# Weight loads and fills of three stages issued inside the norms ahead of them

## The chip, the cores and the metric

The kernel runs on one core of one Trainium2 chip. The metric is the device time of one execution in microseconds, the median of several runs. The engines are TensorE (PE), VectorE (DVE), ScalarE (ACT), GpSimd (POOL) and SyncE (SP); SP issues nearly all DMAs of this kernel, and a DMA's issue takes time on SP's instruction queue (SPq in the rows).

## What is computed

A small vision tower over 4 pictures of 64 channels: 2048 of 4096 tokens are kept and a class token is put ahead (2049 tokens each), then two blocks. The part that matters here is the first block:

```python
h = h + _L0_attn_ref(_layernorm(h), Wqkv, bqkv, W0, b0)      # 8 heads of 64
h = h + _L0_ffn_ref(_layernorm(h), ln1_w, ln2_w, wq, wk, wv, wo, router_w, w1, w2, w3)

def _L0_ffn_ref(x, ...):
    h = _rmsnorm(x, ln1_w)
    # grouped attention: 4 query heads, 2 key heads of 16, with rotation, causal
    x = x + y @ wo.T
    flat = _rmsnorm(x, ln2_w).reshape(-1, Cx)
    # 8 experts, the best two of each token by a softmax router
    for e in range(NE):
        hh = silu(flat @ w1[e].T) * (flat @ w3[e].T)
        out = out + weights[:, e:e+1] * (hh @ w2[e].T)
    return x + out
```

The second block (a spectral filter and a tree of experts) isn't touched by the change.

## The kernel before

The activations are kept channel-first, 64 rows of 4 x 2049 columns, in scratch tensors in HBM (h0, x_att, h1, x_ln, x_rms, x_mid, x_moe, ...). The program is a row of stages: select, norm n0, attention (`stage_attn`), norm n1, grouped attention (`stage_gqa`), norm n3, experts (`stage_moe`), norm n4 and so on. A stage opens a `Room`, which hands out SBUF, PSUM and semaphores, runs one block in which each engine has its own instruction list, and closes with the clearing of its semaphores and a barrier of all engines. So no instruction of a stage starts before the stage ahead has ended, and a stage ends only when its stores have landed (`sp.wait_ge(stored, ...)` is SP's last line).

A norm (`stage_norm`) loads its input in 12 DMAs on SP (two halves of six column pieces, line 445; the constants and the norm weight come after the first piece, lines 447 and 450), forms means and variances on TensorE with squares from GpSimd (line 488), takes the inverse roots on ScalarE, scales on VectorE (lines 517 and 520), and stores each piece in two DMAs as soon as it is scaled (line 457). n0 and n1 make a layer norm, n1 also an rms norm from that (x_ln first, x_rms second), n3 an rms norm.

At the head of the attention SP loads the weights W (line 657) and the first batch's x_att (xqk, line 659), the bias row and the constants C (lines 660, 661), then, once VectorE has zeroed two tiles, eight slices of W0 (line 666), b0 (bo, line 667), the values xv (line 668) and the residual hr (line 669). ScalarE waits for `w_loaded` (W, bias row, C) and permutes W into Wp and the bias into Bp with 16 copies (lines 874, 875); TensorE then turns Bp (line 752), waits for xqk (`staged` at 64) and projects the first head pair in six pieces (line 776). Each piece leaves PSUM in two halves, one by ScalarE (lines 886, 889), one by VectorE (lines 967, 970), and the next piece waits for both. VectorE waits for `loaded` (the eight W0 slices and bo) before its first half. When all pieces are out, SP swaps halves of q and k between partitions, and the scores begin (line 858).

At the head of the grouped attention SP loads C, the three projection weights (wall, lines 1197 to 1199), three tiles of x_rms (xs, line 1206), the rotation table rt (121 rows of 3264 words, line 1217), then, when GpSimd has zeroed woin, wo (woin, line 1219), and two tiles of x_ln (xlb). GpSimd has five memsets (lines 1244 to 1248). All engines wait for one semaphore, `loaded`, at 96, that is for all six weight transfers; then come two transposes (lines 1265, 1266), four copies on ScalarE and the projection of the first tile (line 1275).

At the head of the experts SP loads C, two copies of the router (rin), the two halves of f that the router needs (moe_fs, lines 1561, 1562), then, after two memsets on GpSimd (lines 1616, 1617), sixteen slices of the expert weights (in13 by lines 1567 to 1570, twice, in2 by lines 1573 to 1576, twice), the other two quarters of f (lines 1577, 1578) and residuals. TensorE turns the router, waits for f, forms the logits in 136 products (line 1642), and only then waits for the expert weights and turns them (line 1646), while VectorE picks the best two experts.

Of the kernel before, what the change touches and what calls it, by code (L numbers as in the profile page):

```python
# [387 lines left out]
def stage_norm(nc, name, h_in, outs, consts, kinds, weights):  # L388
# [8 lines left out]
    with ExitStack() as ctx:  # L397
# [42 lines left out]
        with nc.Block() as block:  # L440
            @block.sync
            def _(sp):
                for j, (c0, c1) in enumerate(cols):
                    for side in range(2):
                        sp.dma_start(T[0][64 * side:64 * side + 64, c0:c1], h_in[:, 2 * side * N + c0:2 * side * N + c1]).then_inc(loaded[j], 16)
                    if j == 0:
                        sp.dma_start(mean[:, :], consts[:, 128 * MEAN64:128 * MEAN64 + 128]).then_inc(small_loaded, 16)
                        for i, wt in enumerate(weights):
                            for side in range(2):
                                sp.dma_start(w[64 * side:64 * side + 64, i:i + 1], wt.rearrange("(p a) -> p a", a=1)).then_inc(small_loaded, 16)  # L450
                for k, out in enumerate(outs):
# [24 lines left out]
            def _(pool):  # L476
                pool.wait_ge(padded, 1)
# [57 lines left out]
def stage_attn(nc, h_in, xn, wqkv, bqkv, w0, b0, consts, h_out):  # L535
# [15 lines left out]
    with ExitStack() as ctx:  # L551
        r = Room(nc, ctx, "att")
        W = r.sb("W", [128, 3 * 512])
        Wp = r.sb("Wp", [128, HP, 3, 2, 64])
        W0 = r.sb("W0", [128, HP, 2, 64])
        Brow = r.sb("Brow", [3, 512])
# [20 lines left out]
        C = r.sb("C", [128, 8 * 128])  # L577
# [12 lines left out]

        names = ("loaded w_loaded zeroed_dve zeroed_pool permuted wt_turned wt_out mixed mixed_out staged side_done side_out half_out swapped "
                 "prod_ready scores_ready max_ready exp_done joined diff_ready weights_ready at_ready gathered turned y_ready "
                 "resid stored").split()
        S = {n: r.sem(n) for n in names}
# [57 lines left out]
        with nc.Block() as block:  # L652
            @block.sync
            def _(sp):
                for half in range(2):
                    p = slice(64 * half, 64 * half + 64)
                    sp.dma_start(W[p, :], wqkv).then_inc(S["w_loaded"], 16)
                    for kind in range(2):
                        sp.dma_start(xqk[p, kind, 0, :], xsv[:, kind, 0, :]).then_inc(S["staged"], 16)
                sp.dma_start(Brow[:, :], bqkv.rearrange("(c n) -> c n", c=3)).then_inc(S["w_loaded"], 16)  # L660
                sp.dma_start(C[:, :], consts).then_inc(S["w_loaded"], 16)
                w0v = w0.rearrange("(q hp h) o -> hp h q o", hp=HP, h=2)
                sp.wait_ge(S["zeroed_dve"], 2)
                for hp in range(HP):
# [3 lines left out]
                sp.dma_start(xv[0:64, 0, PAD:PAD + M3], xsv[:, 2, 0, :]).then_inc(S["staged"], 16)  # L668
# [79 lines left out]
            def _(pe):  # L748
# [5 lines left out]
                pe.wait_ge(S["staged"], 64)  # L754
# [305 lines left out]
def stage_gqa(nc, xl, xr, wq, wk, wv, wo, rope, consts, x_out):  # L1060
# [58 lines left out]
    with ExitStack() as ctx:  # L1119
        r = Room(nc, ctx, "gqa")  # L1120
        C = r.sb("C", [128, 8 * 128])
        eyeb = r.sb("eyeb", [128, 128], BF16)
        maskb = r.sb("maskb", [128, 2, 128], BF16)
        wall = r.sb("wall", [128, 64])
        woin = r.sb("woin", [64, H, 32])
# [4 lines left out]
        rt = r.sb("rt", [T, 2, NT, 96])  # L1130
# [9 lines left out]
        TQ = r.sb("TQ", [T, 2, 4, H, 128], BF16)  # L1140
        TK = r.sb("TK", [T, 2, 4, KV, 128], BF16)
# [5 lines left out]
        TM = r.sb("TM", [T, 2, 4, H, 32], BF16)  # L1147
# [7 lines left out]
        names = ("loaded init wts_turned wts_out projected roped v_out parted q_copied k_copied turned turned_out scored maxed dch "  # L1155
                 "m_split m_turned m_out scored_t exped weighted sums_out spread y_scaled y_mixed x_ready").split()
        S = {n: r.sem(n) for n in names}
# [3 lines left out]
        NI, NLOAD = 5, 16 * 6  # L1161
# [31 lines left out]
        with nc.Block() as block:  # L1193
            @block.sync
            def _(sp):
                sp.dma_start(C[:, :], consts).then_inc(S["loaded"], 16)
                sp.dma_start(wall[0:64, :], wq).then_inc(S["loaded"], 16)
                sp.dma_start(wall[64:96, :], wk).then_inc(S["loaded"], 16)
                sp.dma_start(wall[96:128, :], wv).then_inc(S["loaded"], 16)

# [16 lines left out]
                sp.dma_start(rt[:, :, :, :].rearrange("p a t k -> p (a t k)"), rope).then_inc(S["loaded"], 16)  # L1217
                sp.wait_ge(S["init"], 1)
                sp.dma_start(woin[:, :, 0:16], wo.rearrange("o (h d) -> o h d", h=H)).then_inc(S["loaded"], 16)
# [15 lines left out]
            def _(pool):  # L1235
                n = 0

                def first(ins):
                    nonlocal n
                    n += 1  # L1240
                    ins.then_inc(S["init"], 1)
                    pool.wait_ge(S["init"], n)
                tk = TK[:, :, :, :, :].rearrange("p a t h k -> p (a t h) k")
                first(nc.gpsimd.memset(woin[:, :, :], 0.0))
                first(nc.gpsimd.memset(TQ[:, :, :, :, :].rearrange("p a t h k -> p (a t h) k")[:, :, 96:128], 0.0))
                first(nc.gpsimd.memset(tk[:, :, 96:99], 1.0))
                first(nc.gpsimd.memset(tk[:, :, 99:128], 0.0))
                first(nc.gpsimd.memset(TM[:, :, :, :, :], 0.0))
                assert n == NI
# [250 lines left out]
def stage_moe(nc, h_in, xp, f, router_w, w1, w2, w3, wd, consts, h_out):  # L1500
# [8 lines left out]
    with ExitStack() as ctx:  # L1509
        r = Room(nc, ctx, "moe")  # L1510
        C = r.sb("C", [128, 8 * 128])
        in13 = r.sb("in13", [128, NPAIR, 3, 128])
        in2 = r.sb("in2", [128, 2, 3, 128])
        rin = r.sb("rin", [E, 2, 64])
# [1243 lines left out]
```

## Time and profile before

| what | us |
|---|---|
| median of 3 runs (4072.52 to 4079.02) | 4077.76 |
| profiled execution, whole | 4077.61 |
| profiled execution, span from first to last instruction | 4075.8 |
| head of the attention, 271 to 314 | 43 |
| head of the grouped attention, 1785 to 1817 | 32 |
| head of the experts, 2625 to 2691 | 66 |
| norms n0, n1, n3 (235 to 271, 1733 to 1785, 2595 to 2625) | 36, 52, 30 |

All times in rows count from the span's start. A timeline row gives its start, its length, engine, line and operation, what it writes and reads, how many instructions are merged, and in brackets the idle time of its engine just before and what ended it. A row of SPq is the issue of a DMA, not its transfer; issue to landing is in the rows of the DMA view. A row of the windows gives the busy time of each engine in a stretch, the granted clock of TensorE (1.00 is 2.4 GHz, 0.50 is 1.2 GHz), the mean busy share of the 16 DMA engines and what they moved.

### The profile page before, as it was taken

Reading aid. Unit: us, or ns where it says so; the run is one execution under the profiler, and the core shown is the slowest. Engines: PE = TensorE matmul, PEld = TensorE weight load, DVE = VectorE, ACT = ScalarE, POOL = GpSimd, SP = SyncE. Lnnn points to the kernel's source line nnn. Section 1 sums busy time; section 2 is a strip of 40 time slices with the busy share of each in tenths; the row PEclk is TensorE's granted clock in tenths of the full one; section 3 lists DMA queues with packets and bytes.
Section 4 is the critical chain, followed back from the end, with each engine's and each line's share of the span. In section 5 each row is a group of like instructions: output and inputs, shape, how many; then the busy total and the mean of one; then the engine's idle time right before and its main releaser. Section 6 shows DMA issues by size and latency. Waiting matters only on the chain. (4 is left out here: it accounts for less than half of the span.)

```text
span 4075.8 us, 59841 instructions
## 1 busy us (share of the span) xinstructions
PE 3207.7 (79%) x21944; PEld 1563.4 (38%) x21945; DVE 2685.6 (66%) x4528; ACT 2264.3 (56%) x4775; POOL 702.4 (17%) x696
## 2 busy tenths in 40 slices
PE   7549999999999999747787888569977997443385
PEld 5323333333333333223344443322325775333253
DVE  1538999999999999748787877134432333346396
ACT  1138999999899999744565555423332330111243
POOL 1220111111111111120000000034420001102554
PEclk7559999999999999968898989679987899766698
DMA  2042001201100110030000000333323122630112
GB/s 47 1 98 44 21 21 32 50 21 30 32 21 21 42 32 21 6 92 8 6 13 8 11 5 9 86 79 75 74 63 81 35 49 47 146 80 20 33 31 61
DMA packets 114669, 168.36 MB, mean 41 GB/s; under 512 B 67635, under 2 KB 92596, under 8 KB 106444
## 3 DMA queue, kind: packets, MB, share of 16 engines
q1 hardware_dynamic: 99764, 153.24, 16.7%
q0 software_dynamic: 5248, 5.71, 0.5%
q10 hardware_dynamic: 9393, 5.88, 0.5%
q8 instruction: 167, 2.74, 0.3%
q14 instruction: 97, 0.79, 0.1%
HBM read 86.55 MB, written 40.19 MB: 31 GB/s over the span
## 5 line engine op out<-in xcount | busy, mean ns | idle before, releaser
L1020 DVE TENSOR_REDUCE att_NM<-att_ring 121x1 f32<-121x1024 f32 x1088 | 1255.0, 1221 | 85.2 <-PE att_ring L860 84.4
L940 ACT ACTIVATE att_ring<-att_ring,att_NM 121x1024 f32<-121x1024 f32 x1088 | 1186.1, 1090 | 67.7 <-DVE att_NM L1020 64.1
L858 PE MATMUL att_ring<-att_q,att_k 64*121 64x512 f32 x2176 | 1142.5, 628 | 67.0 <-ACT att_ring L940 41.0
L860 PE MATMUL att_ring<-att_q,att_k 64*121 64x512 f32 x2176 | 1142.5, 628 | 0.0
L858 PEld LDWEIGHTS att_ring<-att_q,att_k 64*121 64x121 f32 x2176 | 330.3, 180 | 770.9 <-ACT att_ring L940 608.4
L1394 ACT ACTIVATE gqa_PT<-gqa_ring 121x484 f32<-121x484 f32 (+3 forms) x912 | 360.5, 451 | 203.2 <-PE gqa_ring L1321 136.3
L1438 DVE TENSOR_REDUCE gqa_NM<-gqa_ring 121x1 f32<-121x484 f32 (+1 forms) x720 | 375.3, 580 | 120.7 <-PE gqa_ring L1298 80.3
L860 PEld LDWEIGHTS att_ring<-att_q,att_k 64*121 64x121 f32 x2176 | 330.3, 180 | 0.0
L1321 PE MATMUL gqa_ring<-gqa_QS,gqa_KS 128*121 128x484 bf16 (+3 forms) x912 | 273.9, 332 | 36.0 <-ACT gqa_PT L1394 23.1
L1298 PE MATMUL gqa_ring<-gqa_KS,gqa_QS 128*121 128x484 bf16 (+1 forms) x720 | 253.4, 377 | 41.3 <-ACT gqa_PT L1394 19.2
L1778 DVE TENSOR_TENSOR moe_hh<-moe_sg,moe_p 128x484 f32<-128x484 f32 x204 | 134.4, 659 | 199.9 <-ACT moe_sg L1715 199.9
L1715 ACT ACTIVATE moe_sg<-moe_p 128x484 f32<-128x484 f32 x204 | 117.3, 575 | 218.2 <-PE moe_p L1672 218.2
L1672 PE MATMUL moe_p<-moe_fs,moe_W 64*64 64x484 f32 (+1 forms) x544 | 218.4, 610 | 18.7 <-POOL moe_xw L1625 18.7
L1673 PE MATMUL moe_p<-moe_xw,moe_W 64*64 64x484 f32 (+1 forms) x544 | 218.3, 609 | 0.0
L940 ACT ACTIVATION_READ_ACCUMULATOR att_ring<-att_ring,att_NM 121x1 f32 x1088 | 211.9, 195 | 0.0
L1335 PE MATMUL gqa_pA<-gqa_PT,gqa_V 121*32 121x484 f32 (+3 forms) x1824 | 185.8, 483 | 5.5 <-DVE gqa_YT L1472 4.9
L1321 PEld LDWEIGHTS gqa_ring<-gqa_QS,gqa_KS 128*121 128x121 bf16 x912 | 123.9, 146 | 163.0 <-ACT gqa_PT L1394 71.1
L717 POOL TENSOR_TENSOR att_pr<-att_q,att_k 128x2049 f32<-128x2049 f32 x16 | 72.2, 4512 | 606.9 <-PE att_ring L834 576.5
L726 POOL TENSOR_TENSOR att_WV<-att_VW,att_at 121x2176 f32<-121x2176 f32 x16 | 61.3, 3834 | 634.7 <-DVE att_at L998 574.2
L1298 PEld LDWEIGHTS gqa_ring<-gqa_KS,gqa_QS 128*121 128x121 bf16 x720 | 103.3, 147 | 120.4 <-ACT gqa_PT L1394 37.9
L2587 ACT ACTIVATE tree_pq<-tree_pL,tree_xt 128x64 f32<-128x64 f32 x384 | 89.4, 316 | 108.0 <-DVE tree_both L2699 105.4
L1257 POOL COPY gqa_TK<-gqa_PB 121x128 bf16<-121x128 bf16 (+1 forms) x120 | 27.6, 278 | 696.2 <-DVE gqa_PB L1433 696.1
(454 smaller groups left out, 4858.6 us busy)
## 6 DMA issues: line engine op xcount, KB each, us to landing
moe_xw<-route_weights SPq DMA_DIRECT2D x17, 968.0 KB, 7.2
att_k<-att_k SPq DMA_DIRECT2D x32, 512.2 KB, 7.0
att_q<-att_q SPq DMA_DIRECT2D x32, 512.2 KB, 8.3
n_T<-h SPq DMA_DIRECT2D x40, 192.0 KB, 4.3
by_freq<-stu_Yf SPq DMA_DIRECT2D x32, 160.0 KB
stu_YT<-by_freq SPq DMA_DIRECT2D x8, 640.0 KB, 5.4
moe_fs<-x_moe SPq DMA_DIRECT2D x4, 1028.5 KB, 10.7
sel_X<-in_x SPq DMA_DIRECT2D x4, 1024.0 KB
```

What stands on the lines that cost most here:

```text
L858: nc.tensor.matmul(to[0:TT, 0:512], lo[0:64, par, TT * t:TT * t + TT], mlo[0:64, par, CK * ck:CK * ck + 512], start=True, stop=True)
L860: nc.tensor.matmul(to[0:TT, 512:1024], hi[64:128, par, TT * t:TT * t + TT], mhi[64:128, par, CK * ck + 512:CK * ck + 1024], start=True, st ...
L940: nc.scalar.activation(to[0:TT, :], to[0:TT, :], ACT.Exp, bias=NM[0:TT, turn % 2, g, ck:ck + 1], accum_out=SS[0:TT, turn % 2, g, ck:ck + 1 ...
L1020: nc.vector.tensor_reduce(NM[0:TT, turn % 2, g, ck:ck + 1], slot("score", turn, n)[0:TT, :], AX.X, ALU.max, negate=True).then_inc(S["max_r ...
L1298: ins = nc.tensor.matmul(to[0:T, 0:T * k], QS[:, par, h, T * t:T * t + T], KS[:, par, h // 2, GW * kg:GW * kg + T * k], start=True, stop=n ...
L1321: ins = nc.tensor.matmul(to[0:T, 0:T * k], KS[:, par, h // 2, T * s:T * s + T], QS[:, par, h, T * t0:T * (t0 + k)], start=True, stop=(s != ...
L1335: nc.tensor.matmul(pA[32 * i:32 * i + 32, o:o + T * k], V1[:, par, s, i // 2, :], PT[:, H * (n % QUADS) + i, 0:T * k], start=(s == 0), sto ...
L1394: nc.scalar.activation(PT[:, i % (QUADS * H), 0:T * k], bank("scores", n, h)[0:T, 0:T * k], ACT.Exp).then_inc(S["exped"], 1)
L1438: nc.vector.tensor_reduce(NM[:, u % 2, h, t % 4, kg:kg + 1], bank("maximum", n, 0)[0:T, 0:T * k], AX.X, ALU.max, negate=True).then_inc(S[" ...
L1672: nc.tensor.matmul(p1[cols, n % 3, 0:MC], W13[lo, g, cols], fs[lo, MC * i:MC * i + MC], start=True, stop=True).then_inc(S["up1"], 1)
L1673: nc.tensor.matmul(p3[cols, n % 3, 0:MC], W13[hi, g, cols], xw[hi, i % 3, :, e, :], start=True, stop=True).then_inc(S["up3"], 1)
L1778: nc.vector.tensor_tensor(hh[:, n % 4, :], sg[:, n % 3, :], p3[:, n % 3, 0:MC], ALU.mult).then_inc(S["hid_ready"], 1)
```

## The change

`stage_norm` takes two functions more: `next_loads`, which SP calls after the norm's last load and before its first store, and `next_fills`, which GpSimd calls at the head of its block, ahead of the squares. The attention, the grouped attention and the experts now open their own Room first, take the tiles and semaphores that the early steps need, and call their norm from inside; the rest of their tiles is taken when the norm has given its own back. Moved into the norms are:

- n0: both halves of W, the bias row and C of the attention (4 DMAs). In the attention xv is now issued ahead of the W0 slices, and TensorE's wait before the projections covers xv as well (`staged` at 80 instead of 64).
- n1: C, the three projection weights, wo and the rotation table (6 DMAs), and the five memsets on GpSimd. SP waits in between for the first memset.
- n3: C, two router copies and the sixteen slices of expert weights (19 DMAs), and the two memsets on GpSimd. SP waits in between for the memsets.

```diff
-def stage_norm(nc, name, h_in, outs, consts, kinds, weights):
+def stage_norm(nc, name, h_in, outs, consts, kinds, weights, next_loads=None, next_fills=None):
...
+                if next_loads:
+                    next_loads(sp)
                 for k, out in enumerate(outs):
                     for j, (c0, c1) in enumerate(cols):
                         sp.wait_ge(scaled, NC * k + min(2 * j + 2, NC))
...
             def _(pool):
+                if next_fills:
+                    next_fills(pool)
                 pool.wait_ge(padded, 1)
...
+        stage_norm(nc, "n0", h_in, [xn], consts, ["ln"], [], next_loads=early_loads)
...
                 sp.wait_ge(S["zeroed_dve"], 2)
+                sp.dma_start(xv[0:64, 0, PAD:PAD + M3], xsv[:, 2, 0, :]).then_inc(S["staged"], 16)
                 for hp in range(HP):
                     for h in range(2):
                         sp.dma_start(W0[64 * h:64 * h + 64, hp, h, :], w0v[hp, h]).then_inc(S["loaded"], 16)
                 sp.dma_start(bo[:, :], b0.rearrange("(p a) -> p a", a=1)).then_inc(S["loaded"], 16)
-                sp.dma_start(xv[0:64, 0, PAD:PAD + M3], xsv[:, 2, 0, :]).then_inc(S["staged"], 16)
...
-                pe.wait_ge(S["staged"], 64)
+                pe.wait_ge(S["staged"], 80)
...
+        stage_norm(nc, "n1", h_in, [xl, xr], consts, ["ln", "rms"], [norm_w], next_loads=early_loads, next_fills=early_fills)
...
+        stage_norm(nc, "n3", xp[:, 0:B * N], [f], consts, ["rms"], [norm_w], next_loads=early_loads, next_fills=early_fills)
```

SP at the head of the attention, before (att_W is W at line 657 and W0 at line 666, att_xqk and att_xv are the first batch's input):

```order
L657 DMA att_W<-in_L_attn_Wqkv 64x1536
L659 DMA att_xqk<-x_att 64x683 x2
L657 DMA att_W<-in_L_attn_Wqkv 64x1536
L659 DMA att_xqk<-x_att 64x683 x2
L660 DMA att_Brow<-in_L_attn_bqkv 3x512
L661 DMA att_C<-in_consts 128x1024
L666 DMA att_W<-in_L_attn_W 64x64 x8
L667 DMA att_bo<-in_L_attn_b 64x1
L668 DMA att_xv<-x_att 64x683
L669 DMA att_hr<-h 64x2049
```

SP from the last loads of n0 to the head of the attention, now (the branches are the stage's end and start):

```order
L445 DMA n_T<-h 64x258 x2
L568 DMA att_W<-in_L_attn_Wqkv 64x1536 x2
L569 DMA att_Brow<-in_L_attn_bqkv 3x512
L570 DMA att_C<-in_consts 128x1024
L459 DMA x_att<-n_T 64x768 x10
L459 DMA x_att<-n_T 64x258 x2
L440 UNCONDITIONAL_BRANCH
L666 UNCONDITIONAL_BRANCH
L671 DMA att_xqk<-x_att 64x683 x4
L674 DMA att_xv<-x_att 64x683
L677 DMA att_W<-in_L_attn_W 64x64 x8
L678 DMA att_bo<-in_L_attn_b 64x1
```

The four weight issues stand ahead of n0's stores, and bo has behind the stage's start four xqk, xv and eight W0 issues ahead of it.

GpSimd around n1 and the head of the grouped attention, before:

```order
L488 TENSOR_TENSOR n_SQ<-n_T 128x384 x22
L440 UNCONDITIONAL_BRANCH
L60 ISA
L1234 UNCONDITIONAL_BRANCH
L1244 MEMSET gqa_woin 64x128
L1245 MEMSET gqa_TQ 121x32x32
L1246 MEMSET gqa_TK 121x16x3
L1247 MEMSET gqa_TK 121x16x29
L1248 MEMSET gqa_TM 121x1024
```

Now the five memsets stand ahead of n1's squares:

```order
L1146 MEMSET gqa_woin 64x128
L1148 MEMSET gqa_TQ 121x32x32
L1150 MEMSET gqa_TK 121x16x3
L1152 MEMSET gqa_TK 121x16x29
L1154 MEMSET gqa_TM 121x1024
L492 TENSOR_TENSOR n_SQ<-n_T 128x384 x22
```

SP from n3's stores to the head of the experts, before:

```order
L457 DMA x_moe<-n_T 64x768 x10
L457 DMA x_moe<-n_T 64x258
L457 DMA x_moe<-n_T 64x290
L440 UNCONDITIONAL_BRANCH
L1556 UNCONDITIONAL_BRANCH
L1558 DMA moe_C<-in_consts 128x1024
L1560 DMA moe_rin<-in_L_ffn_router_w 8x64 x2
L1561 DMA moe_fs<-x_moe 64x4114
L1562 DMA moe_fs<-x_moe 64x4114
L1567 DMA moe_in<-in_L_ffn_w 128x4x64
```

The same place now, from the last of the sixteen expert slices on (the other fifteen, the two router copies and C stand directly ahead of it, behind n3's loads):

```order
L1558 DMA moe_in<-in_L_ffn_w 64x2x42
L459 DMA x_moe<-n_T 64x768 x10
L459 DMA x_moe<-n_T 64x258
L459 DMA x_moe<-n_T 64x290
L440 UNCONDITIONAL_BRANCH
L1599 UNCONDITIONAL_BRANCH
L1601 DMA moe_fs<-x_moe 64x4114
L1602 DMA moe_fs<-x_moe 64x4114
L1603 DMA moe_fs<-x_moe 64x4114
L1604 DMA moe_fs<-x_moe 64x4114
```

All nineteen weight issues stand ahead of the stores of n3, and all four quarters of f come directly behind the stage's start.

## Rows read from the trace of the kernel before

**Rows 1.** Timeline, head of the attention: start, us, engine, line, operation, [idle before].
```profile
271.08 0.49 SPq L657 DMA_DIRECT2D att_W<-in_L_attn_Wqkv  x1
...
271.63 1.23 SPq L659 DMA_DIRECT2D att_xqk<-x_att  x2
272.09 1.62 DVE L951 MEMSET att_xv<- 65x1878 f32 x1 [0.34 <-issue]
...
275.76 4.95 SPq L666 DMA_DIRECT2D att_W<-in_L_attn_W  x8
280.76 0.58 SPq L667 DMA_DIRECT2D att_bo<-in_L_attn_b  x1
...
281.99 1.06 ACT L874 COPY att_Wp<-att_W 128x128 f32<-128x128 f32 x3 [16.48 <-DMA att_C<-in_consts]
...
287.84 1.51 PE L776 MATMUL att_ring<-att_xqk,att_Wp 64*128 64x342 f32 x4
...
289.51 0.57 DVE L967 TENSOR_SCALAR att_q<-att_ring,att_bq 128x341 f32<-128x341 f32 x1 [14.03 <-PE att_ring L776]
```

**Rows 2.** Timeline, head of the grouped attention.
```profile
1785.24 0.35 SPq L1196 DMA_DIRECT2D gqa_C<-in_consts  x1
...
1787.30 0.95 POOL L1248 MEMSET gqa_TM<- 121x1024 bf16 x1
...
1803.30 0.30 ACT L1353 CAST gqa_eyeb<-gqa_C 128x128 bf16<-128x128 f32 x1 [23.85 <-DMA gqa_woin<-in_L_ffn_wo]
...
1804.49 2.06 PE L1275 MATMUL gqa_ring<-gqa_wT,gqa_xs 64*121 64x128 f32 x8 [0.46 <-ACT gqa_woT L1357]
```

**Rows 3.** Timeline, SP in n3 and SP and PE at the head of the experts.
```profile
2598.22 6.35 SPq L445 DMA_DIRECT2D n_T<-x_mid  x10
...
2611.03 11.27 SPq L457 DMA_DIRECT2D x_moe<-n_T  x12
...
2624.99 0.36 SPq L1558 DMA_DIRECT2D moe_C<-in_consts  x1
...
2626.39 0.47 SPq L1561 DMA_DIRECT2D moe_fs<-x_moe  x1
...
2639.93 13.99 PE L1642 MATMUL moe_po<-moe_RW,moe_fs 64*121 64x8 f32 x136 [10.69 <-DMA moe_fs<-x_moe]
...
2645.80 0.60 SPq L1577 DMA_DIRECT2D moe_fs<-x_moe  x1
```

**Rows 4.** Timeline, SP in n1: last ten loads, stores of x_ln, of x_rms.
```profile
1736.48 6.35 SPq L445 DMA_DIRECT2D n_T<-h  x10
...
1753.61 14.38 SPq L457 DMA_DIRECT2D x_ln<-n_T  x12
...
1771.48 11.27 SPq L457 DMA_DIRECT2D x_rms<-n_T  x12
```

**Rows 5.** DMA issues of the whole span: count, KB each, median us to landing.
```profile
att_xqk<-x_att SPq DMA_DIRECT2D x16, 170.8 KB, 5.3
...
gqa_xs<-x_rms SPq DMA_DIRECT2D x16, 121.0 KB, 2.6
...
n_w<-in_L_ffn_ln_w SPq DMA_DIRECT2D x4, 0.2 KB, 2.3
```

**Rows 6.** Windows of 1 us: five engines' busy time, PEclk, DMA share, GB/s.
```profile
1799.00:1800.00 1.00, 0.00 (x0) 0.00 (x0) 0.00 (x0) 0.00 (x0) 0.00 (x0) 0.50 0.68 144
...
2627.00:2628.00 1.00, 0.00 (x0) 0.00 (x0) 0.00 (x0) 0.00 (x0) 0.00 (x0) 0.50 1.06 344
...
2640.00:2641.00 1.00, 1.00 (x12) 1.00 (x12) 0.00 (x0) 0.00 (x0) 0.00 (x0) 0.50 1.36 215
```

**Rows 7.** Windows of the grouped attention: PE, PEld, DVE, ACT, POOL, PEclk, DMA, GB/s.
```profile
1817.00:2595.00 778.00, 636.93 (x4654) 324.36 (x4653) 576.09 (x1242) 431.69 (x1159) 26.06 (x114) 0.89 0.03 8
...
1920.00:1930.00 10.00, 7.94 (x37) 3.08 (x36) 8.27 (x14) 4.08 (x8) 0.00 (x0) 0.83 0.10 26
...
2110.00:2120.00 10.00, 9.49 (x44) 4.09 (x45) 8.26 (x16) 4.41 (x9) 0.00 (x0) 0.83 0.10 25
```

## What I predict, and why

> **What bounds the kernel now.** The stages run one after another, with a barrier between them, so each stage's start is a piece of the critical path of its own. I read the timeline at the head of the three stages that the change touches, then the queue of the sync engine (SP) in the norms ahead of them, then the DMA windows, because the change moves transfers and nothing else of weight. The reader is to see three waits.
>
> At the head of the first attention ScalarE does nothing until the last weight transfer has landed: its first copy stands at 281.99 with 16.48 us of idle time put down to att_C, 10.91 us after the stage's first DMA at 271.08 [rows 1]. The first projection follows 5.85 us later, at 287.84, and VectorE takes its half of the first piece at 289.51 [rows 1].
>
> At the head of the grouped attention TensorE, ScalarE and VectorE all wait for gqa_woin, the last of the six weight transfers, which stands behind the big rope table: 1803.30 against a stage start of 1785.24, and the first projection at 1804.49 [rows 2].
>
> At the head of the experts the router waits for f itself (moe_fs), not for weights: 2639.93, 14.94 us after the start at 2624.99 [rows 3]. The expert weights come behind it in the queue, the last is issued by 2645.80 [rows 3], while the router's products run. They are hidden already.
>
> Between the last load and the first store of a norm SP issues nothing: in n1 from 1742.83 (1736.48 + 6.35) to 1753.61, in n3 from 2604.57 (2598.22 + 6.35) to 2611.03 [rows 3, 4]. That is the room the change uses.
>
> **The change, attention.** It takes four DMAs out of the stage's queue and puts them into n0's gap: four issues of 0.62 us are 2.5 us, which fit in a gap like n1's 10.8 us [rows 1, 4]. So the weights are there when the stage starts, and ScalarE's ten microseconds fall away. But the whole 10.91 us isn't won, since something else is late next. VectorE waits for `loaded`, that is for eight W0 slices and b0, before it takes its half of the first piece, and these are still issued inside the stage. Their new place: four xqk issues from 271.08 at 0.62 us each end at 273.6; xv now stands next and waits for its memset, which ends at 273.71 (272.09 + 1.62) [rows 1]; xv's own issue brings it to 274.4, eight W0 issues (4.95 us [rows 1]) to 279.4, and b0 starts there, where it started at 280.76 [rows 1]. A transfer of 64 single words takes 2.3 us from issue to landing [rows 5]: 281.7. TensorE is earlier than that: the copies end 5.85 us after 271.1, at about 277.0; xv issued at 273.75 lands after the 5.3 us that an xqk slice takes under load [rows 5], 279.1, so the added wait for 80 instead of 64 costs at most 2 us there, and behind it stand only the projections; their first piece is ready 1.67 us later (289.51 - 287.84), at 280.7 at the latest, a microsecond before b0. So VectorE starts at 281.7 instead of 289.51: **-7.8 us**. All pieces and the head swap hang on this one by engine waits, so they move with it. Bounds: -10.9 if b0 were early, -6 if b0 takes 4.1 us.
>
> **The change, grouped attention.** Six DMAs go into n1's gap, some 3.8 us of issues at 0.635 us each (6.35 / 10) in a gap of 10.8 us [rows 4]. The five memsets on GpSimd, which end 3.0 us after the stage start now (1787.30 + 0.95 - 1785.24 [rows 2]), go to the head of n1's GpSimd block; there the first square needs a loaded and centred tile whose load is only issued as the norm begins, so I cost them at nothing; without that cover they would cost 3.0 us at most. The transfers are about 2.15 MB by their shapes (1.58 MB of it rope). At 144 GB/s, the rate while rope was in flight [rows 6], they need 15 us from the end of the loads, so the first half of x_ln's stores can be late by several microseconds. That costs nothing: nobody waits for x_ln before n1's end, and the last stores of n1, x_rms, are issued only from 1771.48 [rows 4]. In the stage itself the first DMA is now the first xs tile; it lands 2.6 us after issue [rows 5], at 1787.8, and the small transposes and copies of 1.19 us (1804.49 - 1803.30 [rows 2]) fit in that time. So the first projection moves from 1804.49 to 1787.8: **-16.7 us**, bounds -15.5 (the tile takes 3.8 us) and -17.3 (2.0 us).
>
> **The change, experts.** Here nineteen DMAs (constants, two router copies, sixteen expert slices) are put in front of n3's stores. At 0.635 us they take 12.1 us from 2604.57 and end at 2616.6, where the first store was ready at 2611.03 [rows 3]. The stores no longer wait for data then and are bound by issue, 12 x 0.635 = 7.6 us: the last is out at 2624.3 instead of 2622.30 (2611.03 + 11.27 [rows 3]), a loss of 2.0 us. The other end: in before the same DMAs with two moe_fs issues among them took 20.8 us (2624.99 to 2645.80 [rows 3]), since SP was held while 2.1 MB of moe_fs lay ahead; 19.7 us without those two would end the stores at 2631.9, a loss of 9.6 us. Ahead now lie only the last loads and 0.5 MB of constants, so I take a value near the low end, **+2.6 us**. In return moe_fs is issued at the stage's start, 1.40 us earlier (2626.39 - 2624.99 [rows 3]), and the constants, 0.52 MB or 1.5 us at 344 GB/s [rows 6], no longer lie ahead of it. By queue order the later of the two governs: **-1.5 us**, at most -2.9. The two memsets on GpSimd are hidden in n3 as in n1. Experts together **+1.1 us**, bounds -0.9 and +8.2.
>
> Expert slices of 256-byte rows moved at 215 GB/s with the DMA share at 1.36, against 344 GB/s at 1.06 for the 4 KB rows of the constants [rows 6]. The Trainium skill ("DMA: Bandwidth & Descriptors", Specifications) says that transfers below 512 B miss the line rate; the trace agrees in direction. If by that page the slices ran at half of 344, an estimate of 0.8 us more for their 0.7 MB, the experts' term would read +1.9.
>
> **Sum.** -7.8 - 16.7 + 1.1 = -23.4 us. The profiled execution took 4077.61 us (span 4075.8), a tenth of a microsecond from the median of 4077.76: **4054.2 us**.
>
> **Rivals.**
> Held queue. SP is held in n3 as it was in the experts' stage: +9.6 instead of +2.6, 4061.2 us. For it: the 20.8 us [rows 3]; against it: a quarter of the bytes ahead.
> Attention whole. b0 lands before VectorE needs it and ScalarE's copies alone set the pace: -10.9 instead of -7.8, 4051.1 us. Against it: the issue count above.
> Moved, not hidden. The weights lie ahead of the norms' stores and push each norm's end back by their own transfer time, so the change doesn't do what it says. 1.32, 2.15 and 1.57 MB are 5.04 MB, at 215 GB/s [rows 6] 23.4 us back, of 26.0 us won (7.8 + 16.7 + 1.5): 4075.0 us, no change. Against it: the gaps of 10.8 and 6.5 us without issues [rows 3, 4], and the slack of x_ln. The Trainium skill (same page, Queues, rings and completion order) says that one DMA engine consumes its descriptors in ring order, which is the mechanism of this rival; no row here shows a store right behind a weight.
> Grouped attention at the lower clock. Its 778 us hold 637 us of TensorE at a mean granted clock of 0.89 [rows 7], so some 171 us (2 x 0.11 x 778) lie at the lower of the two levels. If the earlier start changed the gaps so that it lay there longer, each microsecond would cost half of one, times the busy share of 0.82: 0.41. 57 us more undo the gain, 77 us more make the kernel slower by 0.2%, and twice the 171 us give 4054.2 + 70 = 4124 us. Against it: the clock dips alike in each of the four batches, 0.83 at 1920 and again 190 us later at 2110 [rows 7], so it follows the stage's own gaps, which keep their order.
>
> **How the numbers follow.** Forecast 0.70; held queue 0.12; attention whole 0.08; moved, not hidden 0.06; lower clock 0.04. A measurement of this kernel can tell 0.2%, or 8.2 us, from no change. The first three are faster by more than that: 0.90; same 0.06; slower 0.04. Low end: -10.9 - 17.3 - 0.9 = -29.1, or 4048.5, less 3 for the spread of the runs (4072.5 to 4079.0): 4045. High end: -6 - 15.5 + 8.2 = -13.3, or 4064.3, and 1 for the spread: 4065. That leaves out the last two cases.
>
> **What would show it.** In the changed kernel ScalarE's first weight copy should stand within a microsecond of the attention's first DMA, and VectorE's first piece some 10.6 us after it, released by b0 if the profile names it; a piece at 8 us would mean that b0 wasn't binding. The grouped attention's first projection should stand 2.6 us after its first DMA, released by gqa_xs. n1 should keep its length; n3 should be longer by 2 to 3 us with SP issuing without a gap from loads to stores, and the router should start some 13.4 us after the experts' first DMA. The prediction is wrong if n0 or n1 get longer, if SP's issues in n3 take much over 12 us, or if the grouped attention's length or clock differ from before.

## The result, and the profile after

The changed kernel takes 4053.6 us (median of 5 runs, 4045.7 to 4059.6) against 4076.5 us for the kernel before beside it (5 runs, 4072.5 to 4079.0): ratio 0.9945, 95% interval 0.993 to 0.996. The forecast was 4054.2 us. Its profiled execution took 4053.81 us, with a span of 4052.0 us and a mean granted clock of 0.876, the same mean as before.

One profiled execution can mislead by several microseconds in stretches that nobody touched. So the table gives each stretch in three profiled executions of the kernel before (the one shown ahead, and two that were taken beside the experiments) and in two of the changed kernel. A head runs from the stage's first DMA to the instruction named.

| stretch, us | before, three executions | changed, two executions | forecast | measured, means |
|---|---|---|---|---|
| n0 | 35.8, 35.5, 36.6 | 35.8, 35.5 | 0 | -0.3 |
| attention, to the first score product | 42.7, 42.7, 43.5 | 35.9, 34.9 | -7.8 | -7.6 |
| n1 | 51.7, 51.9, 51.7 | 51.7, 51.4 | 0 | -0.2 |
| grouped attention, to the first projection | 19.2, 18.8, 19.0 | 2.6, 2.6 | -16.7 | -16.4 |
| grouped attention, the rest | 790.8, 791.1, 786.2 | 785.5, 785.4 | 0 | see below |
| n3 | 29.7, 29.7, 29.2 | 30.6, 31.0 | +2.6 | +1.2 |
| experts, to the router | 14.9, 14.8, 14.8 | 12.8, 13.0 | -1.5 | -2.0 |
| first up product to the end | 1385.1, 1387.3, 1391.1 | 1391.4, 1386.5 | 0 | see below |

The three heads and n3 together give -7.6 - 16.4 + 1.2 - 2.0 = -24.8 us, the forecast -23.4, the two medians -22.9.

Timeline of the changed kernel, head of the attention (start, us, engine, line, operation, [idle before]):

```profile
270.78 3.43 SPq L671 DMA_DIRECT2D att_xqk<-x_att  x4
270.80 1.06 ACT L884 COPY att_Wp<-att_W 128x128 f32<-128x128 f32 x3 [5.78 <-PEq L61]
...
274.25 0.59 SPq L674 DMA_DIRECT2D att_xv<-x_att  x1
...
274.89 5.07 SPq L677 DMA_DIRECT2D att_W<-in_L_attn_W  x8
...
277.59 1.51 PE L786 MATMUL att_ring<-att_xqk,att_Wp 64*128 64x342 f32 x4 [0.86 <-DMA att_xv<-x_att]
...
280.01 0.59 SPq L678 DMA_DIRECT2D att_bo<-in_L_attn_b  x1
...
282.40 0.57 DVE L977 TENSOR_SCALAR att_q<-att_ring,att_bq 128x341 f32<-128x341 f32 x1 [7.22 <-DMA att_bo<-in_L_attn_b]
283.12 1.51 PE L786 MATMUL att_ring<-att_xqk,att_Wp 64*128 64x342 f32 x4 [4.02 <-DVE att_q L977]
...
306.63 1.18 PE L868 MATMUL att_ring<-att_q,att_k 64*121 64x512 f32 x1 [5.31 <-DMA att_q<-att_q]
```

ScalarE copies weights 0.02 us after the stage's first DMA, where it waited 10.91 us before [rows 1]. VectorE now waits for b0, as forecast: issued at 280.01, used at 282.40. TensorE's second projection can't start until VectorE's half is out, so b0 holds the chain; TensorE had its first projection done 3.3 us earlier (277.59 + 1.51).

GpSimd's fills and SP's queue in n1, and the head of the grouped attention:

```profile
1726.27 0.20 POOL L1146 MEMSET gqa_woin<- 64x128 f32 x1 [12.99 <-POOLq L61]
...
1728.31 0.95 POOL L1154 MEMSET gqa_TM<- 121x1024 bf16 x1
...
1735.59 0.59 SPq L1159 DMA_DIRECT2D gqa_C<-in_consts  x1
...
1738.47 0.55 SPq L1165 DMA_DIRECT2D gqa_rt<-in_rope  x1
1746.41 14.36 SPq L459 DMA_DIRECT2D x_ln<-n_T  x12
1764.27 11.27 SPq L459 DMA_DIRECT2D x_rms<-n_T  x12
1777.99 1.74 SPq L1238 DMA_DIRECT2D gqa_xs<-x_rms  x3
...
1780.63 1.60 PE L1290 MATMUL gqa_ring<-gqa_wT,gqa_xs 64*121 64x128 f32 x6 [1.74 <-DMA gqa_xs<-x_rms]
```

The six issues fill 3.4 of the 10.9 us between loads and stores. x_ln's first store is issued 20.15 us after n1's first DMA (1726.26), where it was issued 20.06 us after it (1753.61 [rows 4] less 1733.55), and the twelve issues take 14.36 us where they took 14.38 [rows 4]. An issue isn't the transfer, though. By the DMA packets in the trace the table's rows move until 1749.9, and the first six x_ln stores, issued behind them, have their last packet 26.6 us after n1's first DMA instead of 25.8. Nobody waits for it, as the prediction said. The first projection is released by gqa_xs and no longer behind the wait for woin [rows 2].

n3 and the head of the experts, SP and TensorE:

```profile
2575.50 0.59 SPq L1542 DMA_DIRECT2D moe_C<-in_consts  x1
...
2576.85 0.41 SPq L1549 DMA_DIRECT2D moe_in<-in_L_ffn_w  x1
...
2585.71 0.61 SPq L1558 DMA_DIRECT2D moe_in<-in_L_ffn_w  x1
2586.37 7.71 SPq L459 DMA_DIRECT2D x_moe<-n_T  x12
2596.71 0.46 SPq L1601 DMA_DIRECT2D moe_fs<-x_moe  x1
2597.23 1.47 SPq L1602 DMA_DIRECT2D moe_fs<-x_moe  x1
...
2600.02 0.60 SPq L1611 DMA_DIRECT2D moe_hx<-h  x1
...
2609.50 14.00 PE L1666 MATMUL moe_po<-moe_RW,moe_fs 64*121 64x8 f32 x136 [12.50 <-DMA moe_fs<-x_moe]
```

SP issues from the loads to the last store with no gap longer than 0.34 us. The stores, which took 11.27 us while they waited for data [rows 3], now take 7.71 and wait for nothing.

### The profile page after: what moved, and what is told of

Its sections match the earlier page's. It is cut to its first block and busy times, and to the rows that moved or that the text cites. A ratio compares the mean times of both kernels' runs of the same rounds, so it can differ in the third digit from the quotient of the medians.

```text
span 4052.0 us, 59841 instructions
## 1 busy us (share of the span) xinstructions
PE 3210.9 (79%) x21944; PEld 1563.8 (39%) x21945; DVE 2684.9 (66%) x4528; ACT 2261.2 (56%) x4775; POOL 701.3 (17%) x696
## 3 DMA queue, kind: packets, MB, share of 16 engines
q1 hardware_dynamic: 99764, 153.24, 16.7%
q10 hardware_dynamic: 9393, 5.88, 0.5%
## 5 line engine op out<-in xcount | busy, mean ns | idle before, releaser
L1336 PE MATMUL gqa_ring<-gqa_QS,gqa_KS 128*121 128x484 bf16 (+3 forms) x912 | 270.8, 327 | 35.9 <-ACT gqa_PT L1409 23.1
L1313 PE MATMUL gqa_ring<-gqa_KS,gqa_QS 128*121 128x484 bf16 (+1 forms) x720 | 253.1, 376 | 41.3 <-ACT gqa_PT L1409 19.2
L1696 PE MATMUL moe_p<-moe_fs,moe_W 64*64 64x484 f32 (+1 forms) x544 | 219.3, 611 | 19.1 <-POOL moe_xw L1649 19.1
```

The source lines that it names most:

```text
L1313: ins = nc.tensor.matmul(to[0:T, 0:T * k], QS[:, par, h, T * t:T * t + T], KS[:, par, h // 2, GW * kg:GW * kg + T * k], start=True, stop=n ...
L1336: ins = nc.tensor.matmul(to[0:T, 0:T * k], KS[:, par, h // 2, T * s:T * s + T], QS[:, par, h, T * t0:T * (t0 + k)], start=True, stop=(s != ...
L1696: nc.tensor.matmul(p1[cols, n % 3, 0:MC], W13[lo, g, cols], fs[lo, MC * i:MC * i + MC], start=True, stop=True).then_inc(S["up1"], 1)
```

## The experiments

All edits but the first group's are made to the changed kernel. Ratios are to the kernel before on the same chip, with 95% intervals.

**One part at a time, and the whole again.** In `att_only` two of the three stages and their norms are as before, in `gqa_only` and `moe_only` likewise; the edit is to leave the other two parts of the diff out.

> The changed n0 and attention, with n1, grouped attention, n3 and experts as before. Theory (each part acts at its own stage's head and nowhere else): start of the attention to its first score product 35.9 us as with the whole change (42.7 before), grouped attention's head 19.2 us and experts' head 14.9 us as before; kernel some 6.8 us under before, ratio 0.998. Rival (the loads are moved, not hidden): n0 longer than 35.8 us by 2 to 6 us, ratio 1.000. On the grouped attention's length from its first projection to n3's first DMA, 790.8 before and 785.5 with the whole change: if it is chance of the granted clock in the last 20 us, it can read 790.8 or 785.5 here; if the earlier weights of the grouped attention cause it, it is 790.8 here.

> The changed n1 and grouped attention, the other two stages and their norms as before. Theory: n1 51.7 us, stage start to first projection 2.6 us instead of 19.2, kernel 16.6 us under before, ratio 0.996. Rival (moved, not hidden): n1 longer by up to 10 us, the 2.15 MB at 215 GB/s, ratio 0.998. The length from first projection to n3's first DMA: 785.5 if the earlier weights cause the shorter end, 785.5 or 790.8 if it is chance of the clock.

> The changed n3 and experts, the other stages as before. Theory: n3 30.5 us instead of 29.7, experts' start to the router 12.8 us instead of 14.9, so -1.3 us together, no difference in the kernel's time that can be measured, ratio 0.9997. Rival (held queue): n3 longer by up to 9.6 us, ratio 1.002. The length from the grouped attention's first projection to n3's first DMA is 790.8 if the earlier weights of that stage set it, 785.5 or 790.8 if it is chance.

> The whole change again, a second profiled execution of the same program. Theory: the heads read as in the first profile within 0.2 us (attention 35.9, grouped attention 2.6, experts 12.8), while the stretches between them, the grouped attention after its first projection (785.5) and the experts' first up product to the end (1391.3), differ by several us from the first profile, because the clock is granted a little differently each time. Rival (these stretches belong to the change): both read as in the first profile within 1 us. Ratio 0.9945 by the sum of the three parts.

| kernel | ratio | n0, n1, n3 | heads: attention, grouped attention, experts | rest of grouped attention |
|---|---|---|---|---|
| attention alone | 0.9983 (0.9973 to 0.9993) | 36.3, 51.9, 28.8 | 35.7, 19.1, 14.6 | 782.8 |
| grouped attention alone | 0.9964 (0.9951 to 0.9976) | 36.3, 51.5, 28.8 | 42.7, 2.7, 14.8 | 785.3 |
| experts alone | 0.9997 (0.9988 to 1.0007) | 36.4, 51.9, 30.7 | 42.8, 19.0, 12.9 | 786.3 |
| all, again | 0.9945 (0.9928 to 0.9961) | 35.5, 51.4, 31.0 | 34.9, 2.6, 13.0 | 785.4 |

Each head shortens in its own kernel and in no other, and the three ratios add up: -0.17% - 0.36% - 0.03% = -0.56%, against -0.55% for the whole. n0 and n1 don't get longer. n3 does, 28.8 without its part and 30.7 to 31.0 with it; the experts' head gives it back. So the experts' part is worth nothing that can be measured, as expected.

**What holds the attention: b0.**

```diff
-                dve.wait_ge(S["loaded"], 16 * (1 + 2 * HP))
 
                 def piece_half(turn, i, pP):
...
                     if j == 0:
+                        dve.wait_ge(S["loaded"], 16 * (1 + 2 * HP))
                         dve.wait_ge(S["resid"], 16 * b + 16)
```

> The whole change, but VectorE's wait for the eight W0 slices and b0 stands where b0 is used (ahead of the first residual addition) and no longer ahead of the first piece. Theory (b0 is what the first piece waits for): the piece stands 7.7 to 8.4 us after the attention's first DMA, released by TensorE's projection, instead of 10.7 to 11.6 released by b0; start to first score 32 to 33 us instead of 34.9 to 35.9; kernel 3 us under the whole change, ratio to before 0.994. Rival (b0 is only the last named, the pace is set by the copies and projections): the piece and the first score stay where they were.

Timeline of this kernel, head of the attention:

```profile
271.17 3.47 SPq L671 DMA_DIRECT2D att_xqk<-x_att  x4
...
278.08 1.51 PE L786 MATMUL att_ring<-att_xqk,att_Wp 64*128 64x342 f32 x4 [0.96 <-DMA att_xv<-x_att]
...
279.75 0.57 DVE L976 TENSOR_SCALAR att_q<-att_ring,att_bq 128x341 f32<-128x341 f32 x1 [4.18 <-PE att_ring L786]
...
280.44 0.59 SPq L678 DMA_DIRECT2D att_bo<-in_L_attn_b  x1
```

VectorE takes its half at 8.6 us after the stage's first DMA, released by TensorE, and before b0 is even issued. With the same length of the xqk issues (3.47 here, 3.43 in the changed kernel) the piece stands 3.0 us earlier (8.58 against 11.62) and the head is 32.8 instead of 35.9 us. The ratio, 0.9934 (0.9917 to 0.995), moves the right way by 0.1%, within its interval, so the gain rests on the stretch. The piece is 0.2 us later than the 8.4 expected at most, with the xqk issues a microsecond longer than the 2.5 counted on. b0 was the next wait, and was worth 3 us.

**What n3's longer time buys: nothing.** The sixteen slices go back into the experts' stage:

```diff
         def early_loads(sp):
             sp.dma_start(C[:, :], consts).then_inc(S["loaded"], 16)
             for a in range(2):
                 sp.dma_start(rin[:, a, :], router_w).then_inc(S["loaded"], 16)
-            sp.wait_ge(S["zeroed"], 2)
-            for k, w in enumerate((w1, w3)):
...
                 sp.dma_start(fs[hi, half_cols[1]], f[:, half_cols[1]]).then_inc(S["fa_loaded"], 16)
+                sp.wait_ge(S["zeroed"], 2)
+                for k, w in enumerate((w1, w3)):
...
```

> The whole change, but the sixteen slices of expert weights are issued in the experts' stage again, behind the first two quarters of f; constants, router and fills stay in n3. Theory (n3 is longer because its stores queue behind 19 issues, and the slices were hidden by the router anyway): n3 28.8 to 29.7 us instead of 30.5 to 31.0, experts' start to router 12.9 as with the whole change, router to first up product 51 as in all runs; 1.6 us under the whole change. Rival (the slices' early place shortens the experts): router later by up to 2 us, or router to up longer than 51.2, which eats the gain.

Timeline of this kernel, n3's stores and the head of the experts:

```profile
2582.71 11.09 SPq L459 DMA_DIRECT2D x_moe<-n_T  x12
2596.48 0.46 SPq L1587 DMA_DIRECT2D moe_fs<-x_moe  x1
2596.99 0.59 SPq L1588 DMA_DIRECT2D moe_fs<-x_moe  x1
...
2599.14 2.87 SPq L1595 DMA_DIRECT2D moe_in<-in_L_ffn_w  x1
...
2603.62 5.02 SPq L1594 DMA_DIRECT2D moe_in<-in_L_ffn_w  x1
...
2609.48 14.00 PE L1666 MATMUL moe_po<-moe_RW,moe_fs 64*121 64x8 f32 x136 [12.72 <-DMA moe_fs<-x_moe]
```

n3 takes 28.9 us, its stores wait for data again (11.09 us), and the router still starts 13.0 us after the stage's first DMA. From the router to the first up product it takes 51.05 us, where it took 50.81 before and 51.16 in the changed kernel. Two slices are held in the queue for 2.87 and 5.02 us behind the two moe_fs transfers, and nobody waits for them. So the slices' early place costs n3 some 2 us (30.6 and 31.0 in the changed kernel) and gives nothing; the experts' gain comes from the constants and the router alone. The ratio is 0.9935 (0.9918 to 0.9951); its interval overlaps the whole change's, so this too rests on the stretches.

**How much room n1 has.** The rotation table is loaded twice, once into a tile that nobody reads:

```diff
+        rt2 = r.sb("rt2", [T, 2, NT, 96])
...
+            sp.dma_start(rt2[:, :, :, :].rearrange("p a t k -> p (a t k)"), rope).then_inc(S["loaded"], 16)
             sp.dma_start(rt[:, :, :, :].rearrange("p a t k -> p (a t k)"), rope).then_inc(S["loaded"], 16)
```

> The whole change, with the rotation table loaded a second time into a tile that nobody reads, ahead of the real load, and the stage waiting for seven instead of six loads: 1.58 MB more in n1. Theory (x_ln's stores have slack, x_rms's stores come much later): the loads end some 10 us later, at about 33 us of n1, still ahead of the x_rms stores at 38 us; n1 51.4 to 51.9 us and the grouped attention's head 2.6 us as before, time as with the whole change. Rival (moved, not hidden): n1 or the head longer by 7 to 11 us, the table's bytes at 215 to 144 GB/s.

Windows of 2 us in this kernel's n1, which starts at 1726.11 (PE, PEld, DVE, ACT, POOL, granted clock, DMA share, GB/s), and its stores:

```profile
1744.00:1746.00 2.00, 1.92 (x6) 0.78 (x5) 0.82 (x2) 1.99 (x5) 0.00 (x0) 1.00 0.66 174
...
1754.00:1756.00 2.00, 2.00 (x4) 1.09 (x4) 1.02 (x2) 1.99 (x5) 1.65 (x3) 0.50 0.58 150
1756.00:1758.00 2.00, 2.00 (x4) 1.02 (x4) 2.00 (x3) 1.97 (x4) 1.41 (x3) 0.50 0.74 164
```

```profile
1746.24 14.36 SPq L459 DMA_DIRECT2D x_ln<-n_T  x12
1764.10 11.28 SPq L459 DMA_DIRECT2D x_rms<-n_T  x12
```

One of these windows in the changed kernel, whose n1 starts at 1726.26:

```profile
1754.00:1756.00 2.00, 2.00 (x4) 1.09 (x5) 0.85 (x2) 1.99 (x5) 1.66 (x3) 0.50 0.00 0
```

By the DMA packets the table ends 33.9 us after n1's first DMA here, 23.7 us after it in the changed kernel. The first six x_ln stores are issued at the same time as there, but their last packet comes 35.1 us after n1's first DMA instead of 26.6. So over 8 us of x_ln's slack are used, and n1 takes 51.8 us and the head 2.6 all the same. The ratio is 0.9944 (0.9927 to 0.9961). n1 hides the table a second time.

**What the cover is worth.** Each norm issues the early loads ahead of its own loads:

```diff
             def _(sp):
+                if next_loads:
+                    next_loads(sp)
                 for j, (c0, c1) in enumerate(cols):
...
-                if next_loads:
-                    next_loads(sp)
```

> The whole change, but each norm issues the next stage's loads ahead of its own loads and not behind them, so the norm's compute no longer covers them. Theory (the gap between a norm's loads and its stores is what pays for the transfers): n0 longer by 3 to 5 us (1.3 MB), n1 by 8 to 13 (2.15 MB, mostly the table), n3 by some 9.6 (19 issues, 11.3 us, ahead of its loads instead of 1.6 us of delay of its stores); together 21 to 27 us, so nearly all of the gain is gone, ratio to before 0.999 to 1.001. Rival (the place doesn't matter, transfers run beside each other anyway and only issue time counts): 2.5 + 3.8 + 9.6 = 16 us, ratio 0.998. Heads of the three stages as with the whole change in both.

Timeline of this kernel, SP's queue in n1:

```profile
1731.42 0.35 SPq L1159 DMA_DIRECT2D gqa_C<-in_consts  x1
...
1734.69 1.11 SPq L447 DMA_DIRECT2D n_T<-h  x2
...
1767.89 15.69 SPq L459 DMA_DIRECT2D x_ln<-n_T  x12
1785.65 11.32 SPq L459 DMA_DIRECT2D x_rms<-n_T  x12
1799.44 1.10 SPq L1238 DMA_DIRECT2D gqa_xs<-x_rms  x2
```

DMA view (count, KB each, median us from issue to landing) of n1's first two loads in the changed kernel, then here:

```profile
n_T<-h SPq DMA_DIRECT2D x2, 192.0 KB, 3.2
...
n_T<-h SPq DMA_DIRECT2D x2, 192.0 KB, 15.0
```

The kernel is slower than before, by a little: 1.0023 (1.0013 to 1.0033), where 0.999 to 1.001 was expected. From their first DMA n0 takes 40.8 us (+5), n1 68.0 (+16.4) and n3 40.0 (+9.2), together some 31 us, more than the 21 to 27 expected and nearly twice the 16 us that issue time alone was put at. In n1 the first x_ln store comes 33.2 us after the norm's first load instead of 20.2: the norm's loads lie behind the table, and the first two land 15.0 us after their issue instead of 3.2. The heads read as with the whole change (34.9, 2.6, 12.9). So the whole gain, and more, hangs on the gap between a norm's loads and its stores.

**The kernel before, again.** Twice, unchanged, for the two stretches that moved without reason.

> The kernel before once more, for a second profiled execution. Theory (the 5.3 us by which the grouped attention's later part was longer in the first profile is a dip of the granted clock at its end, not the change): length from the first projection to n3's first DMA near 786, with the granted clock in its last two stretches of 20 us at 0.91 and 0.74 as in the kernel with the experts' part alone. Rival (the late weights of the grouped attention cause the dip): 790.8, clock 0.68 and 0.59 again.

> The kernel before a third time, for the end of the grouped attention. If its late return of the granted clock belongs to this program, the stage reads 791 us from its first projection to n3's first DMA with the clock at 0.68 and 0.59 in the last two stretches of 20 us, as in the first two profiles; if it comes and goes between executions, it can read 783 to 786 with 0.91 and 0.74, as in the kernels with the attention's or the experts' part alone. Heads of the stages as before: 42.7, 19.0, 14.8.

The first of them read as the profile ahead of the prediction did (791.1 us, 0.68), against its expectation; the second read 786.2 us. The same 20 us of the grouped attention, 760 to 780 us after its first projection, in both:

```profile
2566.63:2586.63 20.00, 16.66 (x170) 8.84 (x162) 5.16 (x4) 10.13 (x53) 0.00 (x0) 0.68 0.04 8
```

```profile
2565.61:2585.61 20.00, 16.48 (x226) 8.99 (x218) 5.16 (x4) 12.85 (x69) 0.00 (x0) 0.91 0.03 7
```

and in the changed kernel, and with the loads ahead of the norms:

```profile
2540.63:2560.63 20.00, 16.00 (x217) 8.72 (x209) 5.44 (x5) 12.34 (x66) 0.00 (x0) 0.91 0.03 7
```

```profile
2562.06:2582.06 20.00, 17.25 (x168) 9.23 (x167) 4.50 (x3) 10.24 (x53) 0.00 (x0) 0.61 0.03 7
```

Behind an idle wait of TensorE of 2.76 us the products at 2547.50 in the changed kernel's first profile, and at 2571.79 in that of the kernel before, begin at 1.2 GHz. In the first 2.4 GHz is granted again within the window 2550 to 2551 (0.63), 3 us on, in the other within the window 2588 to 2589 (0.69), 17 us on. The same program reads 0.68 and 0.91 here, early weights read 0.91 and 0.61, and the kernels with the attention's or the experts' part alone, which have the old grouped attention, were short (782.8 and 786.3). So a difference like the first profiles', -5.3 us, comes between executions of one program, and isn't shown to be the change's. Likewise the stretch behind the first up product: 1385.1, 1387.3 and 1391.1 in three executions of the kernel before, 1391.4 and 1386.5 in two of the changed one. What decides in an execution stays open. It isn't excluded that the change has a part in it: over all profiles here the five executions with late weights read 782.8 to 791.1 us for the rest of the grouped attention, and eight of the nine with early ones 785.2 to 785.7 (the ninth, with the loads ahead of the norms, 787.9). So the early weights may narrow the spread; no run tests it.

**Together.** b0's wait late, the slices back, and xv on a semaphore of its own:

```diff
-                sp.dma_start(xv[0:64, 0, PAD:PAD + M3], xsv[:, 2, 0, :]).then_inc(S["staged"], 16)
+                sp.dma_start(xv[0:64, 0, PAD:PAD + M3], xsv[:, 2, 0, :]).then_inc(S["staged_v"], 16)
...
-                pe.wait_ge(S["staged"], 80)
+                pe.wait_ge(S["staged"], 64)
```

> b0's wait late and the slices back, and xv counted on a semaphore of its own, so that the first projection waits for the four xqk loads alone and not for xv. Theory: start to first score 31.5 to 33 us, n3 28.8 to 29.7, router 12.9; 4.5 to 5.5 us under the whole change, near 4047, ratio to before 0.993. If xv isn't what the first projection waits for, the head reads as with b0's wait late alone. Rival: a later wait (the swap of halves, the residual) takes over and the head stays at 35.

> The version with b0's wait late, the slices back and xv on a semaphore of its own, timed in more rounds. Theory (attention's head 3.5 us and n3 2 us shorter than with the whole change): ratio to before near 0.993, head 31.8, n3 28.8, router 12.8. Rival (the two gains are given back elsewhere): ratio 0.9945 as with the whole change, though the two stretches are short.

Timeline of the first of these executions, head of the attention:

```profile
271.94 2.41 SPq L671 DMA_DIRECT2D att_xqk<-x_att  x4
...
277.81 1.51 PE L787 MATMUL att_ring<-att_xqk,att_Wp 64*128 64x342 f32 x4
...
279.48 0.57 DVE L978 TENSOR_SCALAR att_q<-att_ring,att_bq 128x341 f32<-128x341 f32 x1 [3.15 <-PE att_ring L787]
```

4047.4 us (0.9927, 0.9911 to 0.9944) and again 4047.3 us (0.9934, 0.992 to 0.9947). The head of the attention takes 31.8 us in both, n3 28.8, the experts' head 12.7 and 12.9. That is 3 to 4 us less in the attention and 2 us less in n3 than in the changed kernel, and the medians point the same way (4053.6 and 4051.9 for the changed kernel); the intervals of the ratios overlap, so the gain rests on the stretches. xv's own semaphore adds little to it: the first projection stands 5.87 and 5.88 us after the stage's first DMA in these two executions, and 6.02 to 6.14 in the four of other kernels with early attention weights whose xqk issues were as short, so some 0.2 us.

## Why the prediction was right

**Attention, -7.8 forecast, -7.6 measured.** The mechanism held as written: ScalarE starts at once, and b0, behind thirteen issues, is the next wait. VectorE went on 2.39 us after b0's issue (2.3 assumed), and the eight W0 issues took 5.07 (4.95 assumed). In the first profile the piece stood at 11.6 us instead of 10.6, nearly all of it in one term: the four xqk issues took 3.43 us instead of 2.5. In the second profile they took 2.50, and the piece stood at 10.7. With the attention's part alone it stood at 11.5 again, though xqk took 2.39: there the W0 issues took 5.91. From the piece to the first score it is 24.23 us in both kernels (313.74 - 289.51 before, 306.63 - 282.40 after): everything behind the piece moved with it. The wait for xv showed as 0.86 us of TensorE's, hidden under b0's as costed.

**Grouped attention, -16.7 forecast, -16.4 measured.** The first projection stands 2.64 us after the first DMA, as the 2.6 us of a gqa_xs transfer said. n1 has its old length. The fills end at 1729.26, before n1's first square at 1733.48; costing them at nothing was right. So was the slack of x_ln: about a microsecond of it was used here, over 8 us with the table loaded twice, and n1 kept its length in both.

**Experts, +1.1 forecast, some -0.3 measured over all profiles.** Both terms were mis-sized, in the same direction. n3 was costed at +2.6 and measured at +1.2 in the means above, +1.6 over all profiles (29.25 as the mean of five without the part, 30.84 of five with it). The term that was mis-sized is the 0.635 us for each of the nineteen issues: they took 10.9 us from 2575.50 to 2586.37, not 12.1, since eight of the slices go out in 0.39 to 0.51 us. The 0.6 us that the forecast put on top of its own sum of 2.0, for a queue held in part, didn't come either. The stores took 7.71 us, 7.6 in the forecast. The router's -1.5 measured -1.9 over the same ten profiles (14.77 and 12.84): in the first profiles, besides the 1.4 us of earlier issue, the router starts 12.3 us after the second moe_fs issue instead of 13.0 (2597.23 to 2609.50, and 2626.90 to 2639.93). The forecast saw that the slices had been hidden already, and so does the experiment; it didn't price leaving them there, which is the better kernel.

**The total.** 4053.6 us against a forecast of 4054.2 is in part luck: the terms were off by up to 1.4 us, and single executions differ by 5 us and more in stretches that the change doesn't touch.

The sentence on the Trainium skill ("DMA: Bandwidth & Descriptors", Specifications), by which slices of 256-byte rows would run under the line rate, is borne out in direction and cost nothing. Two windows of the changed kernel, as constants and as slices go by:

```profile
2578.00:2579.00 1.00, 1.00 (x4) 0.30 (x2) 0.00 (x0) 1.00 (x1) 1.00 (x3) 1.00 1.01 361
...
2580.00:2581.00 1.00, 1.00 (x4) 0.50 (x4) 1.00 (x2) 1.00 (x4) 0.58 (x1) 1.00 1.22 213
```

213 GB/s at a higher share, but n3's stores weren't ready to move yet. That page of the Trainium skill gives no factor; half of 344 GB/s was the prediction's own estimate, and the 0.8 us that it made of it didn't come.

**The rivals.** The held queue didn't come: the changed kernel issued each slice and each store of n3 within 0.39 to 0.65 us. It is seen where slices lie behind moe_fs, 2.87 and 5.02 us with the slices back. Big transfers ahead aren't enough for it, as the prediction took them to be: behind four moe_fs transfers the changed kernel issues eight moe_hx loads in 0.60 us each. "Attention whole" fell by b0's row, and its -10.9 is reached once b0's wait is late and xv has its own semaphore: the head went from 42.7 to 31.8 us in the last kernel. "Moved, not hidden" fell here by the lengths of n0 and n1. Its mechanism is seen, in x_ln's packets behind the table's and, at its strongest, in the kernel with the loads ahead of the norms, which loses some 31 us by another place in the queue than the rival's 23.4. The Trainium skill's ring order (same page, Queues, rings and completion order) agrees with the norm's loads landing 15.0 us after their issue behind the table, and not 3.2. The lower clock can't be laid to the change; the end of the grouped attention comes out at 0.91 or at 0.61 to 0.68 with early weights and with late ones. The prediction argued that the dips follow the stage's own gaps. At the stage's end that holds for the idle wait at which the clock falls and not for its return: the same program came out either way.

**The signs that it named.** Three read otherwise than forecast: n3 was longer by 1.2 to 1.6 us and not by 2 to 3, the router started 12.8 and 13.0 us after the experts' first DMA and not 13.4, and in the first profile the grouped attention's length and clock differed from before, which the prediction had called a sign of being wrong. Without the further executions of the kernel before, that difference would have been laid to the change.

## What to carry to other kernels

A stage that ends in a barrier pays for its weights at its head; the place to hide them is the gap of the DMA queue between the last load and the first store of the stage ahead, not the queue's head (31 us worse here). Move only what something at the head waits for: loads that were hidden already lengthen the stage ahead by their issue time, and what waits next (here b0, for a use much later) takes part of the gain until its wait is moved to its use. To read a change of 0.5%, compare stretches over several profiled executions: two untouched ones moved by 5 and 6 us in opposite directions.

## What the runs showed beside that

- The four xqk issues take 2.4 to 2.5 us in six profiled executions and 3.43 to 3.48 in three, of kernels whose queue is the same there (two executions of the changed kernel: 3.43 and 2.50). The microsecond lies in the third of the four issues (1.62 to 1.68 us, 0.59 to 0.70 in the others). A head of 35 us so varies by one. What decides is open.
- Behind the two moe_fs transfers the next two slices went out in 0.59 and 0.84 us, then 2.87, 1.09, 0.39 and 5.02. Eight moe_hx loads behind four moe_fs transfers went out in 0.60 each, though they landed 19 us later. So the hold depends on what is issued, and not only on what lies ahead; what about the slices brings it on is open.
- The granted clock can return 3 or 17 us after the same idle wait at the end of the grouped attention, also in the same program: three executions of the kernel before read 790.8 and 791.1 us with the late return, 786.2 without it.
